# Attention scores on half of the TensorE rows, two heads side by side, in a fused transformer layer

**Trace summary.** One profiled execution on the slowest core, in us unless ns is written; L12 is line 12 of the kernel. 1 busy time (PEld: TensorE's weight loads), 2 busy tenths in 40 slices (PEclk: granted clock), 3 DMA queues, 4 the chain that ended last, 5 costly groups with the idle time before them and its releaser, 6 DMA issues.

```text
span 1413.8 us, 21297 instructions; the slowest of 8 cores (1406.5 to 1413.8 us)
## 1 busy us (share of the span) xinstructions
PE 1276.5 (90%) x6489; PEld 617.2 (44%) x6612; DVE 787.9 (56%) x1279; ACT 835.4 (59%) x1177; POOL 37.7 (3%) x67
## 2 busy tenths in 40 slices
PE   2999799999889999998898999988989999789995
PEld 1444344444334644444355444443544444446443
DVE  5865044455558544369584443886734439773055
ACT  4765377777665756766567567665665666513222
POOL 1010100000000000000000000000000000000000
PEclk9999999999999999999999999999999999999998
DMA  9967699999963412215633222165431222576425
GB/s 229 242 171 179 92 135 112 134 117 115 115 171 90 148 64 94 94 49 176 219 97 137 91 94 93 46 199 178 133 122 64 104 87 72 172 240 218 177 74 167
DMA packets 116226, 187.68 MB, mean 133 GB/s; under 512 B 55934, under 2 KB 93828, under 8 KB 105224
## 3 DMA queue, kind: packets, MB, share of 16 engines
q1 hardware_dynamic: 87688, 156.77, 35.8%
q0 software_dynamic: 28416, 29.41, 18.1%
HBM read 178.86 MB, written 45.09 MB: 158 GB/s over the span
## 4 chain that ended last, share of the span: by engine, by line
PE 73%; DVE 8%; ACT 7%; issue 7%; DMA 5%; DVEq 0%; ACTq 0%; POOL 0%; SPq 0%; POOLq 0%
PE PS L1039 14%; PE PS L971 14%; PE PS L957 13%; PE PS L1054 12%; PE PS L993 6%; PE PS L835 4%; PE PS L1018 3%; ACT EB L1541 2%; DMA VV<-Ws 2%; PE PS L1072 2%; DVE AT L1295 2%; PE PS L880 1%; PE PS L859 1%; DVE EB L1285 1%; DMA HT<-SG 1%
## 5 line engine op out<-in xcount | busy, mean ns | idle before, releaser
L1541 ACT ACTIVATE EB<-PS 128x1024 bf16<-128x1024 f32 x512 | 521.1, 1021 | 317.3 <-PE PS L957 302.4
L1285 DVE TENSOR_TENSOR EB<-EB,DP 128x1024 bf16<-128x1024 bf16 x512 | 351.9, 689 | 416.8 <-ACT EB L1541 415.2
L971 PE MATMUL PS<-EB,VV 128*128 128x512 bf16 x988 | 299.0, 382 | 19.2 <-DVE AT L1295 9.7
L957 PE MATMUL PS<-QP,KT 128*128 128x512 bf16 x1007 | 302.5, 381 | 5.5 <-ACT EB L1541 3.0
L1039 PE MATMUL PS<-HT,RG 128*128 128x256 bf16 (+1 forms) x1391 | 250.8, 323 | 19.8 <-ACT H L1583 12.7
L1054 PE MATMUL PS<-RG,H 128*128 128x512 bf16 x1007 | 243.6, 379 | 9.3 <-ACT H L1583 8.3
L1039 PEld LDWEIGHTS PS<-HT,RG 128*128 128x128 bf16 x1408 | 138.0, 99 | 118.6 <-issue 24.8
L1054 PEld LDWEIGHTS PS<-RG,H 128*128 128x128 bf16 x1024 | 99.7, 98 | 131.0 <-issue 12.2
L957 PEld LDWEIGHTS PS<-QP,KT 128*128 128x128 bf16 x1024 | 100.0, 98 | 128.6 <-issue 10.8
L971 PEld LDWEIGHTS PS<-EB,VV 128*128 128x128 bf16 x1024 | 97.1, 98 | 127.5 <-issue 35.0
L1583 ACT ACTIVATE H<-PS,sm 128x256 bf16<-128x256 f32 (+1 forms) x176 | 98.1, 567 | 72.3 <-PE PS L1039 72.2
(11 more groups left out here) (139 smaller groups left out, 951.7 us busy)
## 6 DMA issues: line engine op xcount, KB each, us to landing
RG<-wcW SPq DMA_DIRECT2D x64, 1024.0 KB, 5.4
RG<-wcWo SPq DMA_DIRECT2D x8, 1024.0 KB, 10.9
wcW<-W1a POOLq DMA_DIRECT2D x8, 1024.0 KB, 21.5
wcW<-W2a POOLq DMA_DIRECT2D x8, 1024.0 KB, 18.6
Y<-x1sp SPq DMA_DIRECT2D x16, 512.0 KB, 5.3
RG<-wcS SPq DMA_DIRECT2D x8, 1024.0 KB, 6.1
out<-Y SPq DMA_DIRECT2D x16, 512.0 KB, 3.1
XT<-x1sp SPq DMA_DIRECT2D x12, 512.0 KB, 4.1
```

The costliest lines, as they stand in the source:

```text
L957: m = te.matmul(K.bank(2 * (n % 2) + hh), K.KT[:, T * p + 128 * uc:T * p + 128 * uc + 128], K.q_of(p, hh), start=True, stop=True, skip_gro ...
L971: m = te.matmul(K.bank(4 + hh), K.v_weights(uc, 2 * p + hh), K.eb(n)[:, 512 * hh:512 * hh + 512], start=uc == 0, stop=uc == 15, skip_group ...
L1285: ve.tensor_tensor(eb3, eb3, dp, ALU.mult).then_inc(S.pm, 1)
L1541: sc.activation(K.eb(n), K.PS[:, 1024 * sl:1024 * sl + 1024], AF.Exp, bias=-12.0, scale=1.0).then_inc(S.exp, 1)
```

**Timings so far.**

- median of 3 runs: 1420.39 us (1416.19 to 1526.84)
- profiled execution, its own time: 1415.4 us
- its span in the profile, slowest core: 1413.8 us
- TensorE busy: 1276.5 us, 90% of the span
- ScalarE busy / VectorE busy: 835.4 us, 59% / 787.9 us, 56%
- score matmuls, first and last start: 177.8 and 1234.3 us
- granted TensorE clock, mean: 0.985

**Task.**

```python
x = x + 0.5 * ffn(layernorm(x))            # shared expert, 1024 -> 512 -> 1024, squared relu
t = layernorm(x)                           # attention block:
q, k, v = t @ Wq + bq, t @ Wk + bk, t @ Wv + bv
S = q . k per head - 0.01 * |t - u|        # u masked for u < head
P = softmax(S / 8)
h = layernorm(t + (P @ v) @ Wo + bo)
x = x + layernorm(relu(h @ W1 + b1) @ W2 + b2 + h)
x = x + 0.5 * ffn(layernorm(x))
```

**Modification.** Q of a pair of heads is one buffer of 128 rows without zeros, four buffers in turn. The score matmul of a head contracts over 64 rows only: the first head on rows 0 to 63, the second on rows 64 to 127. In the plan, the scores of an even unit are followed at once by those of the next unit; the products with the values and the fills keep their places. All engines follow the new order. The zero fill of Q goes, Q's eviction is one instruction instead of two, and so is its load.

```diff
-    def q_of(self, p, hh):
-        return self.QP[:, 1024 * (p % 2) + 512 * hh:1024 * (p % 2) + 512 * hh + 512]
+    def q_of(self, p):
+
+        return self.QP[:, 512 * (p % 4):512 * (p % 4) + 512]
...
-                self.step("scores", n)
+                if u % 2 == 0:
+                    self.step("scores", n)
+                    self.step("scores", n + 1)
...
             for hh in range(2):
-                m = te.matmul(K.bank(2 * (n % 2) + hh), K.KT[:, T * p + 128 * uc:T * p + 128 * uc + 128],
-                              K.q_of(p, hh), start=True, stop=True, skip_group_check=True)
+
+                lo = 64 * hh
+                m = te.matmul(K.bank(2 * (n % 2) + hh), K.KT[lo:lo + 64, T * p + 128 * uc:T * p + 128 * uc + 128],
+                              K.q_of(p)[lo:lo + 64, :], start=True, stop=True, skip_group_check=True)
             m.then_inc(S.sc, 1)
...
-                w.wait_ge(S.qz, 1)
-                if p >= 2:
-                    w.wait_ge(S.sc, 16 * (p - 1))
-                for hh in range(2):
-                    lo = 64 * hh
-                    sc.activation(K.q_of(p, hh)[lo:lo + 64, :], K.bank(P.bank_of[key])[lo:lo + 64, :], AF.Identity,
-                                  bias=K.bqc[lo:lo + 64, p:p + 1], scale=0.125).then_inc(S.fa, 1)
+                w.wait_ge(S.apply, F.appl[("z", 14)])
+                w.wait_ge(S.d_sp[6], 32)
+                if p >= 4:
+                    w.wait_ge(S.sc, 16 * (p - 3))
+                sc.activation(K.q_of(p), K.bank(P.bank_of[key]), AF.Identity, bias=K.bqc[:, p:p + 1], scale=0.125
+                              ).then_inc(S.fa, 1)
...
-                w.wait_ge(S.sc, n + 1)
+                w.wait_ge(S.sc, 16 * (g - 3))
                 w.wait_ge(S.d_qs[P.q_slot[(tb, p)]], P.qs_at[(tb, p)])
-                for hh in range(2):
-                    lo = 64 * hh
-                    w.wait_ge(S.d_ql[hh], 16 * (g - 8))
-                    sp.dma_start(K.q_of(p, hh)[lo:lo + 64, :], K.q_d[tb, p, lo:lo + 64, :]).then_inc(S.d_ql[hh], 16)
+                w.wait_ge(S.d_ql, 16 * (g - 8))
+                sp.dma_start(K.q_of(p), K.q_d[tb, p]).then_inc(S.d_ql, 16)
...
-    po.memset(K.QP[:, 0:2048], 0.0).then_inc(S.qz, 1)
```

More of the change, by code:

```diff
@@ L85, in __init__ @@
         self.rt, self.rexp, self.rflag, self.flag = one("rt"), one("rexp"), one("rflag"), one("flag")
-        self.qz = one("qz")
         self.d_wc = many("d_wc", 2)
@@ L91, in __init__ @@
         self.d_qs = many("d_qs", 4)
-        self.d_ql = many("d_ql", 2)
+        self.d_ql = one("d_ql")
         self.d_bo = many("d_bo", 2)
@@ L403, in closed, with evict @@
         self.grp[key] = self.ng
-    def evict(self, key, who, n=1):
-        self.cnt[who] += n
+    def evict(self, key, who):
+        self.cnt[who] += 1
         self.out[key] = who, self.cnt[who]
@@ L455, in proj @@
                 elif tq == 0:
-                    self.evict(key, "a", 2)
+                    self.evict(key, "a")
                 else:
@@ L953, in tensor_main @@
             else:
-                for hh in range(2):
-                    w.wait_ge(S.d_ql[hh], 16 * (8 * tb + p - 7))
+                w.wait_ge(S.d_ql, 16 * (8 * tb + p - 7))
             for hh in range(2):
-                m = te.matmul(K.bank(2 * (n % 2) + hh), K.KT[:, T * p + 128 * uc:T * p + 128 * uc + 128],
-                              K.q_of(p, hh), start=True, stop=True, skip_group_check=True)
+                lo = 64 * hh
+                m = te.matmul(K.bank(2 * (n % 2) + hh), K.KT[lo:lo + 64, T * p + 128 * uc:T * p + 128 * uc + 128],
+                              K.q_of(p)[lo:lo + 64, :], start=True, stop=True, skip_group_check=True)
             m.then_inc(S.sc, 1)
@@ L1833, in pool_first @@
             po.dma_start(as8(K.HT[:, :]), piece(K.Wk_d, 0, 1)).then_inc(S.d_wk1, 16)
-    for i in (14, 15):
-        w.wait_ge(S.apply, F.appl[("z", i)])
-        w.wait_ge(S.d_sp[i % 8], 32)
-    po.memset(K.QP[:, 0:2048], 0.0).then_inc(S.qz, 1)
 def pool_general(K, S, G, po, w, again):
@@ L1919, in settled_main @@
         w.wait_ge(S.d_wc[k], 16 * ((len(P.copies()) - k + 1) // 2))
-        w.wait_ge(S.d_ql[k], 16 * 24)
         w.wait_ge(S.d_bo[k], 48)
@@ L1928, in settled_main @@
         w.wait_ge(S.d_out[k], 64)
+    w.wait_ge(S.d_ql, 16 * 24)
     w.wait_ge(S.d_wq1, 16)
```

**Outcome.** Faster: a run takes 0.93% less time than it did.

The median falls from 1418.73 to 1405.78 us (20 runs of each), a ratio of 0.9907 with a 95% interval of 0.9896 to 0.9917: about 13 us are gained. The profiled execution took 1406.77 us, with a span of 1405.2 us on its slowest core.

The account below looks back on a forecast made before the run. TensorE was taken to bound the attention stage until ScalarE's order binds. 110 us less 51 of switches and 0 to 25 of weights left 34 to 59, less 10 to 20 of stalls: about 35 gained, 1385 us, range 1338 to 1422.

Parts of the forecast that it names:

- The saving on TensorE: Attention score matmuls: two heads share a slot, at best 110 us less; 34 to 59 us left after switches and weights.
- a switch of shape: TensorE, between half-row scores and full matmuls: 0.2 us there and back, 256 times with units paired, 51 us.
- the halves overlap: Score matmuls on separate row halves run at once: at best 0.215 us less per unit, 110 us over 512 units.
- a second half's weight load: TensorE, score pairs: the second half's weights may be exposed, about 0.1 us a pair, 0 to 25 us.
- the size of the stalls: Fill groups, above all of 256 columns: two 1.02 us exponentials ahead of ScalarE's evictions give back 10 to 20 us.
- Where it would bind: First token block of the attention stage: ScalarE, busy 201 of 290 us, has least room there.
- The rival that the halves run one after the other: Score matmuls: nothing saved, 51 us of switches and some stalls, about 1480 us; slower was given 0.14.

**Why the gain was 13 us and not 35.**

The forecast was 1385 us: 34 to 59 us gained on TensorE, less 10 to 20 us of stalls. (These terms give 14 to 49 us, with 31 to 32 in the middle; the forecast took 35.) Measured were 1405.78 us, inside the range given of 1338 to 1422, but the gain of 13 us is little more than a third of the one forecast.

For what follows: a unit is the scores of two heads for one tile of keys, and a pair is two units laid one behind the other. Between them lie single matmuls of other layers, the fills; a group of fills sums up in one of two PSUM banks, which ScalarE must empty (evict) before the next group but one.

- **Main cause.** The change lays the pairs into the order of every engine. ScalarE then runs two exponentials, 1.94 us together, before it empties the two PSUM banks of the fills, and TensorE waits for a bank. With the pairs on TensorE alone, and the other engines in their old order, the kernel took 1376.46 us, ratio 0.9698, against 0.9907 for the change. With VectorE alone put back it stayed at 1402.23. The pairing without half rows cost 24 us (1444.91). The waits for ScalarE's evictions of the first feed-forward matmul were 19.1 us before, 34.3 with the change, 14.1 with the pairs on TensorE alone.
- **The saving on TensorE was right, at its upper end.** That a switch of shape costs 0.2 us there and back was read from the kernel before, from a 6-row matmul between full ones. That the halves overlap was shown by no row there; it was a bet that came good. The heads start 0.003 us apart, a switch measured 0.095 us, and a second half's weight load, for which up to 25 us were set aside, shows no cost: 0.23 us a pair, 59 us in all. The Trainium skill, "TensorE: Matmul & The Clock Gate", Why this matters for your kernels, says that matmuls of a short contraction, each on a row group of its own, run at the same time and start at most 4 ns apart; the trace agrees (3 ns). "TensorEngine Tiling (Array Packing)" in the Trainium skill, Key Properties, says that a change of tiling mode drains the engine; the 0.095 us per switch agree with some such cost.
- **The step that failed is the size of the stalls.** The mechanism was named, two exponentials ahead of the evictions, worst for groups of 256 columns, but 10 to 20 us was too little: the stalls rose by 34.5 us (table below), 23 of them ahead of the matmuls of the feed-forward layers, which wait for these evictions. With the pairs on TensorE alone they rose by 3.5. Where fills are 256 columns wide, a group is full after 0.9 us, and two groups fill up while two exponentials run: there 16 units took 36.6 us against 34.2 before, slower outright, and 32.1 with the pairs on TensorE alone.
- **The clock was left out.** Matmuls at half clock (1.2 instead of 2.4 GHz) cost 10 us more in the attention stage. The granted clock (mean of the cores, profiled executions) fell from 0.987 to 0.975. About half of the extra time at half clock is there too with half rows and no pairing (0.980), where the waits are those of before, so it isn't only the gaps that ScalarE's order opens. Together 59 - 34.5 - 10 = 14.5 us, near the 13 us measured. The clock is not what parts the change from the pairs on TensorE alone: as a mean over the cores half clock takes 43.9 us of the stage with the change and 36.3 there, worth at most 4 of the 29 us between them.
- **Where it would bind was half wrong.** Block 0, in which ScalarE is busiest (201 of 290 us), was expected to have least room. It gave most of the gain: 16 of its units took 26.3 us instead of 28.3, and the whole block took 10.9 us less. By these stretches the busy share did not tell where it binds; how soon after a group its bank is wanted again did.
- The rival that the halves run one after the other did not occur.

The table is worked out from the starts of matmuls on the slowest core, from the first score matmul to the last product with the values. A stall is the time by which a matmul starts more than 0.03 us behind the slot of the one before it (0.216 us for 512 columns, 0.109 for 256, 0.095 more at a switch, twice as much at half clock); where a trace lacks a matmul, its weight load stands for it. The cost of half clock is what the slots lengthen by it.

| kernel | stage, us | stalls, us | cost of half clock, us |
|---|---|---|---|
| before | 1059.2 | 78.9 | 7.9 |
| the change | 1046.1 | 113.4 | 18.0 |
| pairing, scores on all rows | 1083.2 | 94.5 | 16.4 |
| half rows, no pairing | 1065.8 | 78.8 | 18.9 |
| half rows, pairs on TensorE only | 1020.7 | 82.4 | 23.6 |

The Trainium skill, "TensorEngine Tiling (Array Packing)", PSUM Bottleneck, warns that tiling speeds up TensorE but not the evacuation of PSUM. The traces agree that the loss sits there, but here it was the order of ScalarE's work rather than its pace: ScalarE was busy for 811.2 of 1405.2 us, and with the same work in its old order the kernel took 29 us less.

**What to carry to other kernels.**

A reorder that suits one engine need not be laid into the order of all: put the pairs where the switch costs, on TensorE, and leave the engines that empty its banks as they were. When two long instructions are put together on an evicting engine, compare their sum (here 1.94 us) with the time in which the producer fills the banks left to it, in the stretch with the shortest groups, not on average. A rare form in the old trace, here one 6-row matmul among full ones, can price a switch before anything is built.

**What was not expected of the hardware.**

The overlap of two half-row matmuls is complete: 0.226 us for two heads against 0.43 us one after the other, with no visible load of the second half's weights. One switch costs the same in either direction, 0.096 us in and 0.093 us out (medians). The time at half clock rose from 37 us (mean of the cores, over the whole span) to 55 with half rows alone, 62 with the pairing alone, and 69 with both; with half rows and pairs on TensorE only it was 58. Why half rows alone raise it, with no longer waits, no run here shows.
